# Second feed-forward products over two PSUM banks, half of the rounding on ScalarE, routing ranks in four groups, and a reordered last layer

## What was changed

- `w2` of the odd tiles from tile 3 on goes to bank 6, the others stay in bank 3; a `w2` waits only for the `h5` that last read its own bank.
- For the first two of the four eighths of each `w1` call pair (`n == 0`), ScalarE writes `hhi` itself, by a second relu from PSUM, and VectorE's rounding copy for them falls away; the count of `half` goes from 4 to 2 in a tile.
- Tokens are ranked in four groups (3, 3, 3 and 2 tiles); the updates of `h` by the flags become a step of their own (`bases`), one turn after the ranks. The ranks' sums and the gathered tokens move to banks 4 and 6.
- In the second attention the exponentials and their sums come earlier in the sweeps of ScalarE and VectorE; TensorE's sweep gets 8 warm-up matmuls in each of its two last turns.
- In the last layer k, q and v are made and rotated one after another, keys first; the residual sums are added by TensorE with an identity matmul, the second norm's squares are summed by ScalarE, gelu and its product go in two halves, and the numbers of warm-up matmuls go from 14, 22, 8 and 4 to 8, 13, 4 and none.
- Early in the kernel three semaphores are merged into others, which moves no work.

```diff
...
 PATS = 5
-ROUTED = ((0, 6), (6, 9), (9, T))
+ROUTED = ((0, 3), (3, 6), (6, 9), (9, T))
...
             return f, tiles, ps[:, 1 + n, 2 * i * RP:(2 * i + tiles) * RP].rearrange("p (n r) -> p n r", n=tiles)
+        def w2_bank(t):
+            return 6 if t % 2 and t > 1 else 3
+        def w2_reads(t):
+            return max([u + 1 for u in range(t) if w2_bank(u) == w2_bank(t)], default=0)
...
                     dve.wait_ge(s["w2"], slot_free(t, n))
-                l = link(dve, "half", 4 * t + 2 * n)
-                l(v.tensor_copy(hi, r))
-                l(v.tensor_tensor(hlo[:, slot(t, n), :, 0:tiles, :], r, hi.bitcast(F32), ALU.subtract), False)
+                if n == 1:
+                    v.tensor_copy(hi, r).then_inc(s["hi"], 1)
+                    dve.wait_ge(s["hi"], t + 1)
+                v.tensor_tensor(hlo[:, slot(t, n), :, 0:tiles, :], r, hi.bitcast(F32), ALU.subtract).then_inc(s["half"], 1)
...
                 l(v.tensor_reduce(ge9[:, 0:n], eq, AX.X, ALU.add))
-                l(v.tensor_scalar(flag9[:, 0:n], ge9[:, 0:n], KSEL - 0.5, None, ALU.is_gt))
+                l(v.tensor_scalar(flag9[:, k % 2, 0:n], ge9[:, 0:n], KSEL - 0.5, None, ALU.is_gt))
+            def bases(k):
+                a, b = ROUTED[k]
+                dve.wait_ge(s["rank9"], N_RANK9 * (k + 1))
                 for t in range(a, b):
-                    v.scalar_tensor_tensor(h[:, t, :], xa[:, t, 0:D], flag9[:, t - a:t - a + 1], h[:, t, :], ALU.mult,
+                    v.scalar_tensor_tensor(h[:, t, :], xa[:, t, 0:D], flag9[:, k % 2, t - a:t - a + 1], h[:, t, :], ALU.mult,
...
-            h5 = lambda t: residual(t, 1, ps[0:R, 3, 0:D], "w2", "h5")
+            h5 = lambda t: residual(t, 1, ps[0:R, w2_bank(t), 0:D], "w2", "h5")
...
                   (vE, AT_CHOICE + 3), (scales, 14, 1), (quantize, 15, 4),
+                  (lambda t: softmax_sum(t, sm7, pr7, "ex7", "pn7", "sum7", S), AT_ATT1 + 2),
...
                   (lambda t: residual(t, 2, op7_ps, "op7", "h7"), AT_ATT1 + 5),
-                  (lambda t: norm_stats(t, 3, "h7", 1), AT_ROUTE),
-                  (lambda t: softmax_sum(t, sm7, pr7, "ex7", "pn7", "sum7", S), AT_ATT1 + 2), (rw, AT_ROUTE + 1),
-                  (whole(token_weights), AT_ROUTE + 1), (whole(rank9), AT_ROUTE + 2),
+                  (lambda t: norm_stats(t, 3, "h7", 1), AT_ROUTE), (rw, AT_ROUTE + 1),
+                  (whole(token_weights), AT_ROUTE + 1), (whole(rank9), AT_ROUTE + 2), (whole(bases), AT_ROUTE + 3),
...
             l(v.tensor_scalar(f[1], f[1], -magic, None, ALU.add))
+            dve.wait_ge(s["sc"], 3)
+            v.scalar_tensor_tensor(t_hn, x_, t_sc[:, 3:4], B("ln1", W3), ALU.mult, ALU.mult).then_inc(s["t_hn"], 1)
...
             v.tensor_scalar(f[2], f[2], -1.0, float(np.pi / 2), ALU.mult, ALU.add).then_inc(s["t_ang"], 1)
-            dve.wait_ge(s["sc"], 3)
-            v.scalar_tensor_tensor(t_hn, x_, t_sc[:, 3:4], B("ln1", W3), ALU.mult, ALU.mult).then_inc(s["t_hn"], 1)
...
                                      ALU.add, t_mm[:, 0:1]))
-            v.tensor_tensor_reduce(t_s3, t_x[:, TOKEN_AT:XA], C("iota", W3), 1.0, 0.0, ALU.mult, ALU.add,
-                                   t_sc[:, 9:10]).then_inc(s["t_row"], 1)
-            dve.wait_ge(s["t_row"], 1)
-            v.tensor_tensor(t_idx[:], t_sc[:, 9:10], C("imrow", W3), ALU.add).then_inc(s["t_row"], 1)
...
             l(v.tensor_tensor(f[3], f[3], C("sign", W3), ALU.mult))
-            dve.wait_ge(s["t_qkv"], 1)
-            n = 2 * H
-            qk = t_qkv[:, 0:2, :].rearrange("p a d -> p (a d)")
-            l(v.tensor_tensor(qk.rearrange("p (n d) -> p n d", n=n), ps[0:W3, 6, :].rearrange("p (n d) -> p n d", n=n),
-                              spread(f[4], 1, [W3, n, HD]), ALU.mult), False)
-            l(v.tensor_tensor(t_rot.rearrange("p (n a d) -> p n a d", n=n, a=2),
-                              ps[0:W3, 6, :].rearrange("p (n a d) -> p n a d", n=n, a=2)[:, :, ::-1, :],
-                              f[3].rearrange("p (a d) -> p a d", a=2).unsqueeze(1).broadcast_to([W3, n, 2, HD // 2]),
-                              ALU.mult))
-            v.tensor_tensor(qk, qk, t_rot, ALU.add).then_inc(s["t_rot"], 1)
-            dve.wait_ge(s["t_rot"], 1)
+            def turned(i, bank, on):
+                dve.wait_ge(s["t_qkv"], on)
+                x = t_qkv[:, i, :]
+                part = t_rot[:, i * D:(i + 1) * D]
+                l(v.tensor_tensor(x.rearrange("p (n d) -> p n d", n=H), ps[0:W3, bank, 0:D].rearrange("p (n d) -> p n d", n=H),
+                                  spread(f[4], 1, [W3, H, HD]), ALU.mult), False)
+                l(v.tensor_tensor(part.rearrange("p (n a d) -> p n a d", n=H, a=2),
+                                  ps[0:W3, bank, 0:D].rearrange("p (n a d) -> p n a d", n=H, a=2)[:, :, ::-1, :],
+                                  f[3].rearrange("p (a d) -> p a d", a=2).unsqueeze(1).broadcast_to([W3, H, 2, HD // 2]),
+                                  ALU.mult))
+                v.tensor_tensor(x, x, part, ALU.add).then_inc(s["t_rot"], 1)
+            turned(1, 6, 1)
+            turned(0, 3, 2)
+            dve.wait_ge(s["t_rot"], 2)
...
             l(v.tensor_tensor(t_p[:, 0, :], q, t_qkv[:, 1, :], ALU.mult), False)
-            dve.wait_ge(s["t_next"], 3)
+            dve.wait_ge(s["t_next"], 2)
...
                               spread(t_s[:, 0, :], 2, [W3, H, HD]), ALU.mult), False)
-            dve.wait_ge(s["t_next"], 2)
+            dve.wait_ge(s["t_next"], 3)
...
                               spread(t_s[:, 1:NSEL, :], 3, [W3, NSEL - 1, H, HD]), ALU.mult))
-            v.tensor_reduce(t_o, t_pv.rearrange("p j d -> p d j"), AX.X, ALU.add).then_inc(s["t_o"], 1)
-            dve.wait_ge(s["t_pj"], 1)
-            l(v.tensor_tensor(t_x1, ps[0:W3, 2, 0:D], x_, ALU.add))
-            v.tensor_tensor_reduce(t_hn, t_x1, t_x1, 1.0, 0.0, ALU.mult, ALU.add, t_sc[:, 5:6]).then_inc(s["sc"], 1)
+            l(v.tensor_tensor(t_o, t_pv[:, 0, :], t_pv[:, 1, :], ALU.add))
+            v.tensor_tensor(t_o, t_o, t_pv[:, 2, :], ALU.add).then_inc(s["t_o"], 1)
+            v.tensor_tensor_reduce(t_s3, t_x[:, TOKEN_AT:XA], C("iota", W3), 1.0, 0.0, ALU.mult, ALU.add,
+                                   t_sc[:, 9:10]).then_inc(s["t_row"], 1)
+            dve.wait_ge(s["t_row"], 1)
+            v.tensor_tensor(t_idx[:], t_sc[:, 9:10], C("imrow", W3), ALU.add).then_inc(s["t_row"], 1)
+            dve.wait_ge(s["t_v"], 2)
...
             v.scalar_tensor_tensor(t_hn, t_x1, t_sc[:, 7:8], B("ln2", W3), ALU.mult, ALU.mult).then_inc(s["t_hn"], 1)
-            dve.wait_ge(s["t_pj"], 3)
-            l(v.tensor_tensor(t_y, ps[0:W3, 6, 0:D], t_x1, ALU.add))
             dve.wait_ge(s["t_base"], 16)
-            v.scalar_tensor_tensor(t_y, t_y, t_x[:, WEIGHT_AT:POSITION_AT], t_b, ALU.mult, ALU.add).then_inc(s["t_y"], 1)
+            dve.wait_ge(s["t_pj"], 4)
+            v.scalar_tensor_tensor(t_y, ps[0:W3, 6, 0:D], t_x[:, WEIGHT_AT:POSITION_AT], t_b, ALU.mult, ALU.add
+                                   ).then_inc(s["t_y"], 1)
...
                 if t >= 1:
-                    act.wait_ge(s["half"], 4 * (t - 1) + 2 * n + 2)
+                    act.wait_ge(s["half"], 2 * (t - 1) + n + 1)
+                if n == 0 and slot_free(t, n):
+                    act.wait_ge(s["w2"], slot_free(t, n))
...
                     last = a.activation(hr[:, n, i, 0:tiles, :], src, ACT.Relu, bias=b1f[:, f, :])
+                    if n == 0:
+                        last = a.activation(hhi[:, slot(t, n), i, 0:tiles, :], src, ACT.Relu, bias=b1f[:, f, :])
...
                   (lambda t: probsT(t, PT7, 2 * S, 2, "pt7", "pv7", "PT7"), AT_ATT1 + 4),
-                  (lambda t: exps(t, pr7, "smx7", "ex7"), AT_ATT1 + 2), (lambda t: norm(t, 3), AT_ROUTE + 1),
+                  (lambda t: norm(t, 3), AT_ROUTE + 1),
                   (lambda t: outT(t, oT7, 7, 2 * RP, "pv7", "op7", "oT7"), AT_ATT1 + 4), (qk7, AT_QKV + 3))
+            act.wait_ge(s["t_T"], 1)
+            a.copy(t_hnT, ps[:, 4, 0:DC * W3].rearrange("p (c r) -> p c r", c=DC)).then_inc(s["t_hnT"], 1)
...
             a.activation(t_f[:, 4, :], t_f[:, 2, :], ACT.Sin).then_inc(s["t_sin"], 1)
-            act.wait_ge(s["t_T"], 1)
-            a.copy(t_hnT, ps[:, 4, 0:DC * W3].rearrange("p (c r) -> p c r", c=DC)).then_inc(s["t_hnT"], 1)
-            act.wait_ge(s["t_qkv"], 1)
+            act.wait_ge(s["t_qkv"], 3)
...
             a.copy(t_oT, ps[:, 4, 0:DC * W3].rearrange("p (c r) -> p c r", c=DC)).then_inc(s["t_hnT"], 1)
+            act.wait_ge(s["t_pj"], 1)
+            a.activation(t_square, ps[0:W3, 2, 0:D], ACT.Square, accum_out=t_sc[:, 5:6]).then_inc(s["sc"], 1)
+            a.copy(t_x1, ps[0:W3, 2, 0:D]).then_inc(s["t_v"], 1)
...
             a.copy(t_hnT, ps[:, 3, 0:DC * W3].rearrange("p (c r) -> p c r", c=DC)).then_inc(s["t_hnT"], 1)
-            act.wait_ge(s["t_pj"], 2)
```

(82 more changed lines are left out.)

## The computation

```python
h = tok(x)                        # layernorm of 16x16 patches, @ W_proj, layernorm, class token, positions
h = h + sparse_attn(ln(h))        # 16 heads, the 11 most important tokens are the keys
h = h + ffn(ln(h))                # relu(x @ Wq1.T + b1) @ Wq2.T + b2, weights rounded to -1, 0, 1; d_ff 1024
h = h + rope_attn(ln(h))          # 16 heads, rotary positions, causal
h = h + routed(ln(h))             # below

def routed(x):
    weights = (x @ router_w)[..., 0] + router_b[0]
    topv, topi = top_k(weights, k)                   # k = int(0.125 * 37) = 4
    sel_mask = weights > topv[:, -1:]
    sel = sort(topi[:, :k - 1])                      # 3 tokens of every image
    xs = x[sel]                                      # 96 tokens in all
    q, kk, v = rope(rms(xs) @ wq), rope(rms(xs) @ wk), rms(xs) @ wv
    x1 = xs + softmax(q kk / 4 + mask) v @ wo
    x2 = x1 + gelu(rms(x1) @ w1) @ w2
    return zeros.at[sel].set(x2 * weights[sel]) + x * (1 - sel_mask)
```

## The kernel as it stood

| what | value |
|---|---|
| median of 3 executions | 361.64 us (360.45 to 364.94) |
| profiled execution: its own time, its span | 361.5 us, 359.7 us |
| TensorE matmul busy (PE) | 314.7 us, 87% of the span |
| TensorE weight load busy (PEld) | 250.4 us, 70% |
| VectorE busy (DVE) | 242.9 us, 68% |
| ScalarE busy (ACT) | 144.2 us, 40% |
| GpSimd busy (POOL) | 172.8 us, 48% |
| chain that ended last | PE 50%, DVE 29%, POOL 8%, issue 8%, ACT 3%, DMA 1% |

### One profiled run, no edit

How to read it: one execution, slowest core, us unless ns; L and a number is a source line. 1 busy time by engine, 2 the same in 40 slices (tenths; PEclk the granted TensorE clock), 3 DMA queues, 4 the chain that set the end, 5 groups by cost and what they waited for, 6 DMA issues and landing times.

```text
span 359.7 us, 7350 instructions
## 1 busy us (share of the span) xinstructions
PE 314.7 (87%) x2653; PEld 250.4 (70%) x2653; DVE 242.9 (68%) x635; ACT 144.2 (40%) x372; POOL 172.8 (48%) x281
## 2 busy tenths in 40 slices
PE   8897998988799979888778999999999986669885
PEld 8675886867587757788768565677777864437673
DVE  3967799389956879786576546666666699574811
ACT  3234675422343346344123345565655741110220
POOL 0588867187423357331423433777666863302001
PEclk9998999889899999999899999999999997857999
DMA  7999400000120000000000012011111110541000
GB/s 226 280 300 235 121 3 2 14 0 2 32 87 2 1 2 3 0 2 1 3 0 2 13 51 67 14 38 40 41 40 41 53 39 27 166 157 34 0 2 11
DMA packets 16985, 19.30 MB, mean 54 GB/s; under 512 B 4457, under 2 KB 14263, under 8 KB 16950
## 3 DMA queue, kind: packets, MB, share of 16 engines
q1 hardware_dynamic: 16854, 18.64, 18.3%
q0 software_dynamic: 96, 0.20, 0.2%
HBM read 16.25 MB, written 2.56 MB: 52 GB/s over the span
## 4 chain that ended last, share of the span: by engine, by line
PE 50%; DVE 29%; POOL 8%; issue 8%; ACT 3%; DMA 1%; SPq 0%; DVEq 0%; POOLq 0%; ACTq 0%
PE ps L1413 6%; PE ps L1439 4%; PE ps L1385 4%; PE ps L1479 4%; DVE hhi L780 3%; PE ps L1344 3%; PE ps L1416 3%; PE ps L1133 3%; PE ps L1316 2%; PE ps L1457 2%; POOL rs L478 2%; PE ps L1181 2%; PE ps L1267 2%; PE ps L1284 2%; PE ps L1143 2%
## 5 line engine op out<-in xcount | busy, mean ns | idle before, releaser
L477 POOL TENSOR_SCALAR rs<-mv 111x1 f32<-111x1 f32 x66 | 17.5, 265 | 96.7 <-DVE mv L615 80.2
L478 POOL TENSOR_TENSOR rs<-rs,mhalf 111x1 f32<-111x1 f32 x66 | 38.4, 582 | 5.5
L1181 PE MATMUL ps<-folded,arena_a 128*111 128x256 f32 x132 | 32.1, 395 | 0.0
L1385 PE MATMUL ps<-w2q,hhi 128*111 128x256 f32 x88 | 22.7, 294 | 9.5 <-DVE h L762 7.8
L762 DVE TENSOR_TENSOR h<-ps,h 111x256 f32<-111x256 f32 x33 | 13.8, 419 | 22.6 <-PE ps L1385 12.4
L1181 PEld LDWEIGHTS ps<-folded,arena_a 128*111 128x111 f32 x132 | 23.4, 184 | 5.0
L544 POOL TENSOR_TENSOR h<-h,row 111x256 f32<-111x256 f32 x33 | 25.3, 769 | 0.0
L567 POOL TENSOR_TENSOR arena_a<-arena_a 111x512 f32<-111x512 f32 x11 | 13.9, 1267 | 22.3 <-DVE arena_a L793 22.3
L1373 PE MATMUL ps<-xhi,w1q 128*128 128x224 f32 (+1 forms) x96 | 23.6, 289 | 0.5 <-issue 0.5
L1385 PEld LDWEIGHTS ps<-w2q,hhi 128*111 128x111 f32 x88 | 15.7, 178 | 10.9 <-DVE hlo L781 10.9
L790 DVE TENSOR_TENSOR arena_a<-ps,cst 111x512 f32<-111x512 f32 x11 | 7.6, 692 | 22.8 <-PE ps L1416 22.8
(11 more groups left out here) (240 smaller groups left out, 836.1 us busy)
## 6 DMA issues: line engine op xcount, KB each, us to landing
arena_a<-in_patches SPq DMA_DIRECT2D x10, 336.0 KB, 9.4
wide<-v_hbm SPq DMA_DIRECT2D x22, 96.0 KB
v_hbm<-v SPq DMA_DIRECT2D x11, 96.0 KB, 1.7
wide<-in_W1T SPq DMA_DIRECT2D x1, 1024.0 KB, 11.6
wide<-in_W2T SPq DMA_DIRECT2D x1, 1024.0 KB, 15.0
wide<-in_w1f SPq DMA_DIRECT2D x1, 1024.0 KB, 5.1
wide<-in_w2f SPq DMA_DIRECT2D x1, 1024.0 KB, 8.3
out<-h SPq DMA_DIRECT2D x10, 96.0 KB
```

What stands on the lines that cost most here:

```text
L477: l(g.tensor_scalar(rs[:, t, 0:1], mv[:, t, 1:2], LN_EPS, None, ALU.add))
L478: l(g.tensor_tensor(rs[:, t, 1:2], rs[:, t, 0:1], mhalf[0:R, :], ALU.pow), shift)
L1181: last = m_.matmul(ps[0:R, 2 + t % 2, 0:D], pT[:, t % 2, c, 0:R], gW[:, c, :], start=(c == 0), stop=(c == PC - 1))
L1385: last = m_.matmul(ps[0:R, 3, 0:D], x[:, q, f % 2, t % 2, 0:R], w2q[:, f, :], start=(f == 0 and x is hhi), stop=(f == FC - 1 and x is hlo))
```

## Measured

Change in run time: -3.6%.

The changed kernel takes 349.98 us (median, 348.15 to 354.15) against 363.29 us before in the same comparison (360.45 to 366.43): a ratio of 0.9642, 95% interval 0.953 to 0.9754, that is 13.3 us less between the medians. The ratio leaves out one run on each side that fell in the slower of two states, over 1.5% above the fastest run of its kernel. The profiled execution took 349.4 us, with a span of 346.5 us.

What follows compares the result with a forecast made beforehand. Bound by TensorE where its queue is full (most of the second attention), elsewhere by chains over several engines; 361.6 - 4.5 - 6 - 6 = 345 us, 344 us with the smaller reorderings, range 336 to 354 us.

Steps and rivals of the forecast that it cites:

- Both terms of the feed-forward layer: Feed-forward: two banks save about 8.6 us of waits, doubled relu costs about 4 us; net gain 4 to 5 us.
- ScalarE's second pass of relu: Feed-forward: first half's bank comes free some 0.84 us later; next first product waits once a pair, about 4 us.
- The routing: Routing: 3.3 us from fewer gathers on the chain, about 3 us from ranks, `h` updates and clock; gain 6 us.
- The last layer: Last layer: fewer warm-ups, keys first, gelu in halves, folded residuals and squares; gain 6 us.
- fewer warm-ups: Last layer start: 28 warm-up records take 5.02 us; 8 calls for 14 give back about 1.7 us.
- keys first: Last layer rotation: VectorE starts only behind all eight qkv records; keys first hides about 2 us.
- squares and sums: Last layer: folded residuals and squares save about 1.4 us.
- gelu in halves with the folded residual: Last layer: gelu in halves and no warm-up there save 0.9 us; folded residuals and squares about 1.4 us.
- The strongest way to the other side: Last layer's clock halves, some 8 us more; relu eats feed-forward gain; about 358 us; chance of the same 0.14.
- the smaller reorderings: Unspecified smaller reorderings in the kernel take the forecast from 345 us to 344 us.

## Looking back

### Why the prediction was right in its range, and where its sum was off

**The main cause is the wait on the one bank of the second products.** The prediction saw that TensorE stood still until VectorE had emptied this bank, and forecast that a second bank removes the wait. That was right: with the second bank alone, put into the old kernel, the time fell to 354.5 us (ratio 0.9758, 0.9688 to 0.9827, some 8.8 us), and the stretch from the second product of tile 2 to the first qkv of the second attention from 38.9 to 30.9 us, of which some 1.5 us are a spell of low clock in the profile of before. The whole change brings this stretch to 30.0 us. The Trainium skill, "PSUM — Partial Sum Buffer", section "PSUM bank collisions raise a hardware error", says to guard PSUM with semaphores by bank (strictly, by bank and group of partitions), not by address. Both kernels do this and their waits follow the bank, 7.8 us with one bank and 1.4 us with the second bank alone, at tile 1, which stays in the first bank; what happens without the guard no run here shows.

**Both terms of the feed-forward layer were mis-sized.** The prediction took one wait of 2.14 us for all of the tiles 3, 5, 7 and 9, 8.6 us; the trace of before has 2.14, 1.85, 1.83 and 0.61 us, 6.4 us. And it took 4 us off for ScalarE's second pass of relu, since the bank of the first products comes free later. That wait is there, but three times 0.56 us, 1.7 us, and VectorE's shorter work removed as much in waits for the low halves. With both roundings back on VectorE the stretch took 30.8 us instead of 30.0 us, and the kernel 349.4 us against 350.0 us: beside the second bank the move costs and gives about nothing. Without the second bank it does give something, since it shortens the same wait: with all second products in one bank again but half of the rounding on ScalarE the stretch took 34.5 us. The stretch became 8.9 us shorter where a net gain of 4.5 us was forecast, again with the 1.5 us of low clock in it.

**The routing was the step that failed.** Forecast were 6 us: 3.3 us since only half of the gathers of the first six tiles would stand on the chain, and 3 us from shorter ranks, later updates of `h` and warm-ups. The three stretches around the routing gave 5.3 - 2.8 - 1.5 = 1.0 us. Smaller groups did shorten the gathers on the chain, from 12 records in 6.5 us to six in 1.9 us. From the last score product to the last update of `h` it took 19.0 us instead of 24.3 us, and 21.9 us with the three old groups, so 2.9 us belong to the groups; the other 2.4 us were not taken apart. What was not counted is that a group also has to be ranked: the first one's eleven small operations now come some 20 us earlier, while VectorE feeds the last score products, and hold VectorE for 5.1 us. From the last qkv to the end of the last score product it took 2.8 us longer; with the three old groups 2.2 of these 2.8 us came back, and the kernel took 351.6 us. Four groups win 0.7 us net in these two stretches.

**Warm-ups are not free in front of a product that something waits for.** The prediction counted the 16 new warm-up matmuls in two turns as a gain by the clock. The first eight took 2.7 us, mostly at half the clock, and stood ahead of the last rank product, which started 4.5 us behind its input. Without the warm-ups it started 2.8 us sooner. The last gathers did become faster, 1.4 us instead of 2.5 us, but the stretch from the last update of `h` to the copy of the gathered tokens grew from 12.2 to 13.7 us, and without the warm-ups it took 12.2 us again. That kernel took 346.7 us, 3.3 us less than the changed one; only 0.7 us of this lie in stretches that the warm-ups reach, and the rest is not explained.

**The last layer came out as forecast,** 5.8 us against 6 us: with the old last layer in its place the changed kernel took 355.1 us, 5.1 us more, of which 4.3 us lie in the last layer. Counted from the copy of the gathered tokens, the first transposes come 2.3 us sooner, the score product against the neighbours' keys 3.8 us, the first feed-forward product 4.3 us and the scatter 5.8 us. By what lies between these events that is 2.3 us for fewer warm-ups and for the normed tokens, which VectorE now writes earlier (forecast 1.7 us), 1.5 us for keys first (2 us), 0.5 us for squares and sums and 1.5 us for gelu in halves with the folded residual (2.3 us together); these four were not tried one by one. 1.6 us of the old layer's length was its warm-ups at the low clock: with the clock up when they started, the old layer took 30.5 us instead of 32.1 us. The strongest way to the other side, a clock that drops in the last layer for want of warm-ups, did not come: the granted clock after is 1.00 from 317 us to the end. Without the warm-ups ahead of the last gathers it did drop once in the layer, which then took 27.0 us instead of 26.3 us.

**The sum.** Forecast were about 17.5 us and 344 us; measured 13.3 us and 350 us, inside the range of 336 to 354 us. The feed-forward layer gave 4.4 us more than its term, the routing 5 us less, 1.4 us were lost in the second attention to a spell of low clock, 1.2 us by chance in the stretch ahead, and the 1 us of the smaller reorderings was not found. So the sum came close partly by luck: two errors of 4 to 5 us went opposite ways.

### What to carry to other kernels

Where an engine works in order, ask of a wait not only which result ends it but what stands ahead of that result in the other engine's queue: a second buffer and a shorter queue then remove the same wait, and their gains do not add. Work that is split so that part of it can start earlier lands in an earlier stage; look in the profile at what its engine feeds there. Fill an idle engine with warm-ups only behind the product that is next on the chain, and count them at the clock that is granted when they start.

### What the runs showed of the hardware

Two operations of the ranks took 1.14 and 1.38 us instead of 0.28 and 0.46 us. The timeline of GpSimd, after, has over the same time

```profile
275.87 1.21 POOL L588 TENSOR_TENSOR arena_b<-arena_b 111x592 f32<-111x592 f32 x1
277.04 1.58 POOL L498 TENSOR_TENSOR wide<-wide,cst 74x768 f32<-74x768 f32 x1
```

and each ends within 0.1 to 0.3 us behind the operation of GpSimd that it overlaps, while a reduction between them (277.25 us, 0.27 us) is not held up. The Trainium skill, "SBUF — State Buffer", section "Who interferes with whom", says that a VectorE instruction with two SBUF inputs contends with a GpSimd instruction that reads SBUF, and one with at most one, outside the modes that use both of VectorE's ports, does not; the trace agrees, 1.14 us against 0.27 us.

The granted clock fell behind a pause in some kernels and stayed up behind the same pause in others. In the changed kernel TensorE idled 0.79 us ahead of the second qkv of the second attention, and the granted clock then fell to half (1.2 GHz) for some 3 us; the stretch from the first to the last qkv took 75.9 us. With the roundings back on VectorE the same pause, with the same busy share of 0.21 in that microsecond, left the clock at 1.00, and the stretch took 74.3 us. The stretches of the changed kernel, one microsecond each:

```profile
195.00:196.00 1.00, 0.21 (x3) 0.20 (x3) 1.00 (x2) 0.74 (x4) 1.00 (x2) 1.00 0.00 0
...
197.00:198.00 1.00, 1.00 (x2) 0.46 (x3) 0.22 (x1) 0.67 (x4) 0.92 (x3) 0.50 0.00 0
```

and those of the kernel with the roundings back on VectorE:

```profile
198.00:199.00 1.00, 0.21 (x3) 0.19 (x3) 1.00 (x2) 0.60 (x2) 1.00 (x2) 1.00 0.00 0
...
200.00:201.00 1.00, 1.00 (x3) 0.35 (x2) 0.50 (x2) 0.35 (x3) 0.92 (x3) 1.00 0.00 0
```

The clock fell there in all four profiled kernels that have both the second bank and half of the rounding on ScalarE (75.9 to 76.0 us), and in none of the other four (74.3 to 74.6 us). Whether this part of the change brings the fall or chance does is not shown: there is one profile of each kernel.

A table load of ScalarE moved onto the chain. With the copy of the transposed tokens now ahead of the sine, the load for the sine starts behind that copy, and VectorE's rotation waits for it:

```profile
320.45 1.28 ACT L1135 ACT_TABLE_LOAD   x1
...
322.17 0.17 DVE L908 TENSOR_TENSOR xT<-xT,cst 96x16 f32<-96x16 f32 x1 [0.85 <-ACT xT L1136]
```

Before, it ran at 315.1 us, well ahead of its use. What it costs was not tried; the wait of 0.85 us is a bound for it.
